# Experts in the first eleven groups, the final norm beside the last five

## The diff under test

- The turns are dealt out anew: groups 0 to 9 have six experts each (`PLAN6`), group 10 has the last four (`PLAN4`, cut as `PLAN` was), groups 11 to 15 have none. In `PLAN6` the shared network's pieces are smaller, since the same 200 matmuls are spread over 18 places instead of 12.
- In groups 11 to 15 (`pe_pure` and its partners) PE does the shared network alone. The first layer's units alternate between two accumulators; the second layer goes to the four banks that the experts used, and a group's second layer runs after unit 0 of the next group. GpSimd adds one z tile at a time and waits for each to land (`pool_down`). The tokens are double-buffered.
- `finish` is gone as a stage. Its 16 blocks are spread over groups 11 to 15, three to a group; block f is the 512 rows of group f and is loaded when that group's z tiles have landed in `total`, and the first after the last expert's scatter. Its steps stand in the engines' lists between the units: VectorE takes statistics after units 1, 3 and 5, ScalarE applies a block after units 2 and 4 and after unit 0 of the next group, GpSimd computes scale and shift after its z tiles. Block 15 comes after everything else.
- Buffers of the weights are reused for the tokens and the blocks in these groups.

```diff
-        PER = EXPERTS // GROUPS
+        SIX, FOUR, MIXED = 6, 4, 10
+        PURE = list(range(MIXED + 1, GROUPS))
+        FIN = 3
-        PLAN = [["0:", 0, 1], [2, 3, 4], [5, "z0", "z1"], ["z2", "z3:", "z3"]]
+        PLAN6 = [["0:", "0;", "1:"], ["1;", "2:", "2;"], ["3:", "3;", "4"], ["5", "z0:", "z0;"], ["z1:", "z1;", "z2:"], ["z2;", "z3:", "z3;"]]
+        PLAN4 = [["0:", "0;", "1"], ["2", "3", "4"], ["5", "z0", "z1"], ["z2", "z3:", "z3;"]]
+        FINISH = {g: list(range(3 * q, 3 * q + 3)) for q, g in enumerate(PURE)}
...
+        def sp_pure(sp, g):
+            q = g - PURE[0]
+            if q == 0:
+                sp.wait_ge(ey_done, EXPERTS + 1)
+            if g + 1 < GROUPS:
+                sp.wait_ge(up_done, UNITS * (g + 1))
+                load_x(sp, g + 1, (q + 1) % 2)
+            if q == 0:
+                sp.wait_ge(added, DMA * EXPERTS)
+            for f in FINISH[g]:
+                load_rows(sp, f)
+        def load_rows(sp, f):
+            if f >= FIN:
+                sp.wait_ge(fin_normed, f - FIN + 1)
+            sp.wait_ge(z_added, DMA * TT * (f + 1))
+            sp.dma_start(fin[f % FIN], total[f * CHUNK : (f + 1) * CHUNK, :].rearrange("(p t) d -> p t d", t=TT)).then_inc(fin_in[f % FIN], DMA)
...
+        def pe_pure(pe, g):
...
+                up(pe, g, u, "", x_t[q % 2])
+                if u == 0 and q:
+                    pe_down(pe, g - 1)
+        def pe_down(pe, g):
+            pe.wait_ge(hid_lo_done, UNITS * (g + 1))
...
+                down(pe, z_banks[t][:], t, "")
...
+        def act_pure(act, g):
+            q = g - PURE[0]
+            for u in range(UNITS):
+                act_unit(act, g, u)
+                if u == 0 and q:
+                    act_finish(act, FINISH[g - 1][2])
+                if u in (2, 4):
+                    act_finish(act, FINISH[g][u // 2 - 1])
...
+        def dve_pure(dve, g):
+            q = g - PURE[0]
+            for u in range(UNITS):
+                dve_hid(dve, g, u)
+                if u == 0 and q:
+                    dve_down(dve, g - 1)
+                dve_hid_low(dve, g, u)
+                if u % 2:
+                    dve_finish(dve, FINISH[g][u // 2])
...
+        def pool_pure(pool, g):
+            if g > PURE[0]:
+                pool_down(pool, g - 1)
+            for f in FINISH[g]:
+                pool_finish(pool, f)
+        def pool_down(pool, g):
+            for t in range(TT):
+                add_z(pool, g, t)
+                pool.wait_ge(z_added, DMA * (TT * g + t + 1))
+                pool.sem_inc(z_free, 1)
...
-def finish(nc, total, out):
...
-    finish(nc, total, out)
```

More of the change, by code:

```diff
@@ L976, in experts @@
         gate_of = st.sbuf("gate_of", [P, EXPERTS])
-        rows = [st.sbuf(f"rows{r}", [P, 1], I32) for r in range(PER)]
+        rows = [st.sbuf(f"rows{r}", [P, 1], I32) for r in range(SIX)]
         gates = [st.sbuf(f"gates{i}", [P, 1]) for i in range(2)]
@@ L1100, in pe_unit @@
                     pe.wait_ge(z_read, TT * (g + 1))
[L1101 to L1125, removed]
@@ L1127, in act_group, with up @@
-        def act_group(act, g, final):
-            for r in range(PER):
-                e, i = PER * g + r, r % 2
+                up(pe, g, u, piece[1:], x_t[0])
+        def up(pe, g, u, mark, xt):
+            if u >= 2 and mark != ";":
+                pe.wait_ge(hid_done, UNITS * g + u + 1)
+            parts = xt.rearrange("p (t l c w) -> p t l c w", t=TT, l=2, c=KD)
+            tiles = [(0, u), (1, FULL + u)] if u < FULL else [(0, 2 * FULL)]
+            for ab, tile in tiles[0:1] if mark == ":" else tiles[1:2] if mark == ";" else tiles:
+                for c in range(KD):
+                    cols = slice(tile * P, tile * P + P)
+                    last = split_product(nc, ps_ab[u % 2][:, ab, :], (sw13[0][:, c, cols], sw13[1][:, c, cols]), (parts[:, :, 0, c, :], parts[:, :, 1, c, :]), c == 0, c == KD - 1)
+            if mark != ":":
+                last.then_inc(up_done, 1)
@@ new lines, in down @@
+        def down(pe, dst, t, mark):
+            toks = slice(t * P, t * P + P)
+            half = FULL // 2
+            for c in range(half) if mark == ":" else range(half, FULL) if mark == ";" else range(FULL):
+                split_product(nc, dst, (hid_hi[:, c, toks], hid_lo[:, c, toks]), (sw2[0][:, c, :], sw2[1][:, c, :]), c == 0, False)
+            if mark == ":":
+                return
+            nc.tensor.matmul(dst, hid_hi[:, FULL, toks], sw2[0][:, FULL, :], start=False, stop=False)
+            nc.tensor.matmul(dst, hid_hi[:, FULL, toks], sw2[1][:, FULL, :], start=False, stop=True).then_inc(z_done, 1)
@@ L1130, in act_group @@
+        def act_group(act, g, plan, final):
+            for r in range(len(plan)):
+                e, i = of_g(g)[0] + r, r % 2
                 act.wait_ge(xet_done, e + 2)
@@ L1136, in act_group @@
                 nc.scalar.activation(e_silu[:], ps_a[:, 0:INTER], ACT.Silu).then_inc(esilu_done, 1)
[L1137 removed]
+                if not (final and r == len(plan) - 1):
                     w13_high(act, e + 1)
[L1140 removed]
+                act_piece(act, g, plan[r][1])
                 act.wait_ge(eht_done, e + 2)
@@ L1149, in act_group, with act_piece @@
                 nc.scalar.activation(ye[i][:], ps_y[:], ACT.Copy, scale=gates[i][:]).then_inc(ye_done, 1)
+        def act_piece(act, g, piece):
+            if piece[0] != "z" and piece[1:] != ":":
+                act_unit(act, g, int(piece[0]))
         def act_unit(act, g, u):
[L1152 to L1161, removed]
@@ L1163, in dve_group @@
-        def dve_group(dve, g, final):
-            for r in range(PER):
-                e, i = PER * g + r, r % 2
+            n = UNITS * g + u
+            w = P if u < FULL else REST
+            act.wait_ge(up_done, n + 1 + UNITS)
+            act.wait_ge(hid_done, n + 1)
+            nc.scalar.activation(silu[u % 2][0:w, :], ps_ab[u % 2][0:w, 0, :], ACT.Silu).then_inc(silu_done, 1)
+            act.wait_ge(hid_done, n + 3)
+            if u == 0:
+                act.wait_ge(z_done, TT * (g + 1))
@@ new lines, in act_unit, with act_finish @@
+            nc.scalar.copy(hid_hi[0:w, u, :], hid[u % 2][0:w, :]).then_inc(hid_hi_done, 1)
+        def act_pure(act, g):
[6 more added lines that the diff above has]
+                    act_finish(act, FINISH[g][u // 2 - 1])
+        def act_finish(act, f):
+            i = f % FIN
+            act.wait_ge(fin_ready, f + 1)
+            if f >= 2:
+                act.wait_ge(fin_out[f % 2], DMA * (f // 2))
+            for t in range(TT):
+                last = nc.scalar.activation(done[f % 2][:, t, :], fin[i][:, t, :], ACT.Identity, bias=shift[i][:, t : t + 1], scale=rstd[i][:, t : t + 1])
+            last.then_inc(fin_normed, 1)
+            act.wait_ge(fin_normed, f + 1)
+            act.dma_start(out[f * CHUNK : (f + 1) * CHUNK, :].rearrange("(p t) d -> p t d", t=TT), done[f % 2]).then_inc(fin_out[f % 2], DMA)
@@ L1176, in dve_group @@
                 nc.vector.tensor_tensor(e_hid_t[1][0:LAST, HT - 1, :], ps_et[0:LAST, (HT - 1) * P : HT * P], e_hid_t[0][0:LAST, HT - 1, :].bitcast(F32), ALU.subtract).then_inc(eht_copied, 1)
-                if not (final and r == PER - 1):
+                if not (final and r == len(plan) - 1):
                     w13_low(dve, e + 1)
[L1179 to L1197, removed]
```

361 lines of the change are left out of this document (201 added, 160 removed).

## The program it belongs to

```python
# x: tokens after attention and the first norm, 8192 x 512
logits = xf @ gate_w.T
scores = softmax(logits); gate_vals, idx = top_k(scores, 6)
# each of 64 experts takes its first 128 tokens
xe = xpad[buf]                                    # 64 x 128 x 512
h  = silu(einsum('ecd,eid->eci', xe, w1)) * einsum('ecd,eid->eci', xe, w3)   # inner width 352
ye = einsum('eci,edi->ecd', h, w2)
routed = (ye[fe, pc] * keep * gate_vals).sum over the 6 experts of a token
z = silu(xf @ sw1.T) * (xf @ sw3.T) @ sw2.T       # shared network, inner width 704
out = layernorm(x + routed + z)
```

## Where the time went without the edit

| | us |
|---|---|
| median of three runs (3659.39 to 3664.67) | 3660.38 |
| the profiled execution: its own time | 3661.02 |
| its span, from first to last instruction | 3659.3 |
| last matmul starts, from the span's start | 3554.02 |
| `finish` starts its first load | 3572.05 |
| last store is issued | 3654.99 |

### Its profile

How to read it: one execution, slowest core, us unless ns; L and a number is a source line. 1 busy time by engine, 2 the same in 40 slices (tenths; PEclk the granted TensorE clock), 3 DMA queues, 4 the chain that set the end, 5 groups by cost and what they waited for, 6 DMA issues and landing times. The chain is left out here.

```text
span 3659.3 us, 57819 instructions
## 1 busy us (share of the span) xinstructions
PE 3222.3 (88%) x17410; PEld 2586.8 (71%) x17410; DVE 2469.0 (67%) x3684; ACT 1986.8 (54%) x3450; POOL 1300.3 (36%) x2128
## 2 busy tenths in 40 slices
PE   8999986899999999999999995199999999999980
PEld 6888874566676766667666764088888888888870
DVE  6777775788888888888888882244544455445444
ACT  2222224777777777777777771144444444444435
POOL 0000001046666666666666667211222222222222
PEclk9999997999999999999999996599999999999995
DMA  6666665465656656656565552366677666766658
GB/s 250 215 230 226 226 228 132 114 162 150 166 153 156 164 151 159 158 152 167 144 162 155 155 145 73 110 183 173 181 208 189 182 181 204 190 183 174 201 129 367
DMA packets 338371, 644.52 MB, mean 176 GB/s; under 512 B 39056, under 2 KB 137936, under 8 KB 333536
## 3 DMA queue, kind: packets, MB, share of 16 engines
q1 hardware_dynamic: 300000, 574.51, 51.6%
q0 software_dynamic: 35840, 50.60, 8.2%
q10 hardware_dynamic: 2304, 16.78, 1.1%
HBM read 422.90 MB, written 219.09 MB: 175 GB/s over the span
## 5 line engine op out<-in xcount | busy, mean ns | idle before, releaser
L746 DVE TENSOR_REDUCE att_neg_max<-att_ps_s 128x1 f32<-128x1024 f32 x512 | 606.7, 1217 | 80.1 <-PE att_ps_s L538 75.3
L651 ACT ACTIVATE att_prob<-att_ps_s,att_neg_max 128x1024 f32<-128x1024 f32 x512 | 571.1, 1116 | 120.7 <-DVE att_neg_max L746 103.7
L538 PE MATMUL att_ps_s<-att_k,att_q 64*128 64x512 f32 x3072 | 433.7, 414 | 57.2 <-ACT att_prob L651 26.3
L834 POOL DMA_INDIRECT slots<-att_entry,att_slot x384 | 401.9, 1047 | 154.9 <-issue 98.7
L538 PEld LDWEIGHTS att_ps_s<-att_k,att_q 64*128 64x128 f32 x3072 | 279.5, 188 | 170.5 <-issue 127.4
L1245 POOL DMA_INDIRECT total<-exp_ye,exp_rows x64 | 107.0, 1671 | 754.8 <-ACT exp_ye L1149 676.1
L498 PE MATMUL att_ps_t<-att_ident,att_diff 128*128 128x128 f32 x2048 | 275.0, 278 | 80.5 <-ACT att_diff_lo L597 80.5
L693 DVE SCALAR_TENSOR_TENSOR att_diff<-att_prob,att_weight 128x1024 f32<-128x1024 f32 x256 | 328.6, 1283 | 7.1
L76 PE MATMUL exp_ps_ab<-exp_x_t,exp_sw_hi 128*128 128x512 f32 x704 | 283.4, 403 | 37.5 <-DVE exp_sw_lo L1326 25.3
L498 PEld LDWEIGHTS att_ps_t<-att_ident,att_diff 128*128 128x128 f32 x2048 | 225.9, 141 | 124.0 <-issue 116.3
L597 ACT CAST att_diff_lo<-att_ps_t 128x512 fp32r<-128x512 f32 x256 | 150.2, 587 | 236.2 <-PE att_ps_t L485 236.1
(11 more groups left out here) (209 smaller groups left out, 8023.5 us busy)
## 6 DMA issues: line engine op xcount, KB each, us to landing
exp_w_raw<-in_w_t SPq DMA_DIRECT2D x64, 1408.0 KB, 6.2
att_k<-k_parts SPq DMA_DIRECT2D x260, 256.0 KB
att_v<-v_parts SPq DMA_DIRECT2D x64, 1024.0 KB, 9.9
att_q<-q_parts SPq DMA_DIRECT2D x260, 128.0 KB
v_parts<-proj_v_out SPq DMA_DIRECT2D x64, 512.0 KB, 3.3
x_parts<-att_x_t SPq DMA_DIRECT2D x64, 512.0 KB
exp_x_t<-x_parts SPq DMA_DIRECT2D x16, 2048.0 KB, 12.5
exp_w_raw<-in_w_t SPq DMA_DIRECT2D x64, 512.0 KB, 4.3
```

The lines of the kernel that those rows point to most:

```text
L538: last = nc.tensor.matmul(ps_s[s][:, cols], q_buf[q % 2][rows, q_part, q_cols], k_buf[q % 2][rows, k_part, cols], start=m == 0, stop=m == 2)
L651: nc.scalar.activation(prob[s][i][:], ps_s[s][:], ACT.Exp, bias=neg_max[:, s, i : i + 1], accum_out=total).then_inc(exp_done[s], 1)
L746: nc.vector.tensor_reduce(neg_max[:, s, i : i + 1], ps_s[s][:], AX.X, ALU.max, negate=True).then_inc(max_done[s], 1)
L834: nc.gpsimd.indirect_dma_start(slots, bass.IndirectOffsetOnAxis(ap=slot[four][:, c : c + 1], axis=0), entry[four][:, c, :], None, bounds_c ...
```

## A guess before measuring

PE bounds the experts' stage, transfers the final norm. Last matmul 3554.25 + 28 + 8.6 + 8 + 2 = 3601, plus a 30.5 us tail, spans 3631.5; forecast time 3632 us, range 3600 to 3680.

## Timing with the edit

The kernel now needs 0.81% less time.

The changed kernel takes 3631.13 us (median of four runs, 3629.01 to 3634.80); the kernel before took 3661.22 beside it (3659.39 to 3664.67). The ratio is 0.9919, with a 95% interval of 0.9907 to 0.9932.

A forecast was written before the change was run, and what follows sets the result against it.

The forecast's parts named there:

- Six experts to a group: Ten groups of six experts: PE waits from smaller shared pieces, less old z-copy waits, +28 us, bounds +11 to +38.
- turn 0: First turn of a six-expert group: PE waits 1.9 us for the hidden layer's low part, bounds 0.6 and 2.7.
- turns 1 and 2: Second and third turns of a six-expert group: hidden layer ready before PE gets there, no wait.
- By the new list the z tiles land just ahead of the issue: Weight loads in six-expert groups: no z tiles beside them, so 6.2 us each and no wait.
- the first rival: Weight ring becomes the bound: 8.7 us loads cost 74 us, 3706; mean landing of 7.6 us loses the gain; chance 0.16.
- The ring: Weight buffers among the experts: a load has 6.6 us, takes 6.2, so it keeps pace without waits.
- Groups without experts: Groups 11 to 15: second-layer waits 8.6 us (0 to 20), last group 8 (6 to 11), slow clock 2.
- I cost the transfers at nothing: Groups without experts: 33 MB in 235 us beside tokens and z tiles, about half the end stretch's rate, adds no time.
- the shorter waits above should not do so: Groups without experts: only the last group's 8 us wait lowers PE's clock, costing 2 us; shorter waits do not.
- Table loads: ScalarE switching between silu and the norm's function: none assumed; bound 16 x 2.6 us, about 16 us let through.
- The second rival: Stalls in groups without experts from table loads (16 us) or slower z tiles (22 us): 3648 to 3655; chance 0.18.
- The tail: Behind the last matmul: serial z tiles at 5.9 us each, then block 15, 30.5 us (27 to 34) instead of 105.

The follow-up runs named there:

- the 512 KB kernel: An unread 512 KB load put ahead of each w1 and w3 load of the changed kernel: 3674.80 us, ratio 1.0032.
- the one with the rows first: Against the changed kernel, group 11's block rows are loaded ahead of the 2 MB of tokens of group 12: 3628.64 us.
- the one with z3 apart: Against the changed kernel, in six-expert groups z2 is added as before and z3 one turn later: 3620.67 us.
- the two with several edits: Changed kernel with ScalarE's block behind unit 5, rows first and last z tiles without waits: 3612.59 us; with z3 a turn later too: 3601.63 us.

## Looking back

### Why the prediction was right, and where it was not

The time is as forecast, 3631 against 3632, and so is the last matmul, 3600.8 against 3601. The mechanism was right; the agreement to 1 us is luck in part. The stage of the experts began 1.8 us earlier than in the execution before (2375.14 against 2376.92), the matmuls lost some 2 us more than I had summed, the tail was 4 shorter, and larger errors cancel inside the terms.

- *The bound* was right: PE among the experts, transfers at the end. With the dealing alone the time goes up, with the norm beside the matmuls it goes down by 51 us.
- *Six experts to a group, +28 (11 to 38).* By the distances between starts PE lost 36.1 us in these groups, against 15.8 before, and some 4 in small gaps behind transposes: +24. Right in size, not in each place, and so by luck: over the groups turn 0 lost some 12 us less than I had, turns 1 and 2 some 8 more and the small gaps 4 more. Turn 3 lost 0.89 by those distances (1.0), turn 4 0.36 (0.45), the z copy 1.05 (1.06 before). Turn 0 lost 0.5 instead of 1.9: its load landed in 6.8 us, in time, and that is my lower bound of 0.6. The step that failed is "By the new list the z tiles land just ahead of the issue": the tiles go out at 2927.16 and take 4.2 and 5.6 us, the load goes out at 2931.42 beside them. So the lateness that the earlier trace rows shows as 8.7 us moved to turn 1, where I had "no wait", and on to turn 2. I had put the ring's lateness down to its turn; it goes with the z tiles, as taking z3 away shows. That the tiles' share of the engines makes it, as the first rival has it of the 8.7, is not shown.
- *The ring* keeps pace with loads of 6.3 us, as I had it. The first rival's point, 7.6 us of mean landing for the whole gain, is what the 512 KB kernel shows: at 7.7 it is 12 us slower than the kernel before beside it (3662.74). Its price beyond that point was too low, since the ring then binds in nearly every turn.
- *Groups without experts, 8.6 + 8 + 2.* The sum is 24.1 against 18.6. The second layer's waits were four of 1.8 (I had three of 2.5 and one of 1.1) and 5.34 (8), 12.5 us against 16.6. The step that failed is "I cost the transfers at nothing": 4.6 us stand ahead of the first layer's units, where I had none, 2.27 of them in group 11, where 2 MB of tokens make the last scatter land in 8.1 us and the rows wait for it. And "the shorter waits above should not do so" was wrong of the clock, as the last section shows: 5.2 us at the lower clock, where I had 2. That the sum is off by less than 6 us is errors that cancel.
- *Table loads*: none. Grouped by line, ScalarE's work from 2380 us on has them in the first turns of groups alone, 18 in the records, and the norm's 64 instructions (44 in the first row, 20 with another tile) with silu between them have none:

```profile
L1249 ACT ACTIVATE exp_loaded<-exp_split,exp_shift,exp_rstd 128x512 f32<-128x512 f32 x44 | 32.3, 804 | 45.9 <-POOL exp_shift L1401 45.9
...
L1201 ACT ACT_TABLE_LOAD x9 | 11.5, 1283 | 0.2
L1205 ACT ACT_TABLE_LOAD x9 | 11.5, 1283 | 0.2
```

- That is what the Trainium skill, ScalarE: Activation LUTs, on table sets, says of identity; this trace agrees. The second rival thus lost the first of its two causes, the 16 us of table loads.
- *The tail, 30.5 (27 to 34)*: 26.5, just under its lower bound. The mis-sized term is a z tile's step, 5.9 us. The second, third and fourth follow each other by 4.6 (3597.11 to 3601.71 to 3606.34; the first took 6.2), and SyncE's load is 4.1 behind the last: the time to landing counts from the issue, so the 0.9 that I had put ahead of it was in it already. From that load to the end it is 16.9 us, where I had summed 17.5.

### What to carry to other kernels

When work is packed closer, ask of each transfer not only in which turn it was late but what ran beside it, and follow that companion to its new place. Work that is put between others in an in-order list costs by what stands behind it: three moves by one place, none of which takes work away, and a dropped wait were worth as much again as the whole change. A ring of buffers that just keeps pace gave up the whole gain of this change for 1.4 us more of landing.

### What the runs showed of the chip

PE's clock fell behind short waits, and not behind all. In the changed kernel, ahead of two second layers and behind them:

```profile
3391.03 0.50 PE L76 MATMUL exp_ps_a<-exp_sw_hi,exp_hid_hi 128*128 128x512 f32 x1 [1.77 <-DVE exp_hid_hi L1297]
...
3535.87 0.50 PE L76 MATMUL exp_ps_a<-exp_sw_hi,exp_hid_hi 128*128 128x512 f32 x1 [1.79 <-DVE exp_hid_hi L1297]
```

```profile
3392.00:3394.00 2.00, 2.00 (x10) 1.64 (x10) 1.94 (x8) 0.00 (x0) 0.03 (x1) 1.00 0.99 393
3537.00:3539.00 2.00, 2.00 (x7) 1.57 (x6) 1.93 (x8) 0.00 (x0) 0.19 (x2) 0.53 1.00 422
3583.00:3585.00 2.00, 1.98 (x5) 1.60 (x6) 2.00 (x4) 0.00 (x0) 0.00 (x0) 0.50 0.02 8
```

Behind 1.77 us the granted clock stays at 1.00; behind 1.79 us it is 0.53 a microsecond later (the 1.2 GHz level for nearly all of the stretch), and eight matmuls start 0.43 us apart instead of 0.23, 1.6 us in all. Behind the 5.34 us it is 0.50 at once. Of nineteen waits of 1.75 to 1.85 us in six kernels (the changed one, the one with the rows first, the one with the last z tiles without a wait, the one with z3 apart and the two with several edits), nine were followed by such a stretch. What decides between them no row here shows, and it wasn't tried. A wait of this length thus cost up to 1.6 us more here than it lasted.
